# Two expert layers around attention: order of row loads and stores, place of the weight splits, and the treatment of the last expert's two blocks

**Profile.** One profiled execution on the slowest core, in us unless ns is written; L12 is line 12 of the kernel. 1 busy time (PEld: TensorE's weight loads), 2 busy tenths in 40 slices (PEclk: granted clock), 3 DMA queues, 4 the chain that ended last, 5 costly groups with the idle time before them and its releaser, 6 DMA issues. The chain is left out here.

```text
span 1733.9 us, 27294 instructions
## 1 busy us (share of the span) xinstructions
PE 1489.6 (86%) x9793; PEld 1049.3 (61%) x9793; DVE 1090.6 (63%) x2543; ACT 759.7 (44%) x1537; POOL 729.0 (42%) x629
## 2 busy tenths in 40 slices
PE   3357999999946899899998998899963999999996
PEld 2257999999944335345443554343332999999995
DVE  7853555444438888878877888778634455445453
ACT  2313444444413255665564555555632344444441
POOL 3763655555544114302432235030144265555572
PEclk8679999999977699999998999999986999999998
DMA  9435444443143212211222212131013254433341
GB/s 339 158 121 186 99 98 98 98 97 94 19 93 125 75 39 61 89 39 38 66 84 90 60 40 73 57 112 56 27 48 110 98 110 98 98 95 93 95 98 65
DMA packets 129869, 157.78 MB, mean 91 GB/s; under 512 B 15534, under 2 KB 118544, under 8 KB 129627
## 3 DMA queue, kind: packets, MB, share of 16 engines
q1 hardware_dynamic: 103192, 120.94, 22.1%
q0 software_dynamic: 24192, 33.69, 10.1%
q10 hardware_dynamic: 2352, 1.42, 0.3%
HBM read 92.45 MB, written 68.87 MB: 93 GB/s over the span
## 5 line engine op out<-in xcount | busy, mean ns | idle before, releaser
L1073 ACT ACTIVATE PR<-bank 128x512 f32<-128x512 f32 (+1 forms) x608 | 329.1, 575 | 222.1 <-PE bank L1062 131.9
L1002 DVE TENSOR_REDUCE MX<-bank 128x1 f32<-128x512 f32 (+3 forms) x608 | 367.1, 655 | 88.8 <-PE bank L987 46.4
L608 DVE CAST HH<-GE 128x512 fp32r<-128x512 f32 x256 | 118.7, 464 | 335.7 <-ACT GE L565 333.2
L565 ACT ACTIVATE GE<-bank 128x512 f32<-128x512 f32 x256 | 153.5, 600 | 342.6 <-PE bank L512 331.7
L694 POOL DMA_INDIRECT token_sum<-YS,GOAL x120 | 205.6, 1714 | 225.4 <-ACT YS L583 186.0
L525 PE MATMUL bank<-W2H,HH 128*128 128x256 f32 x1024 | 291.2, 284 | 8.4 <-DVE HL L610 8.4
L525 PE MATMUL bank<-W2L,HH 128*128 128x256 f32 x1024 | 291.2, 284 | 0.0
L525 PE MATMUL bank<-W2H,HL 128*128 128x256 f32 x1024 | 290.2, 283 | 0.0
L987 PE MATMUL bank<-STK,STQ 96*128 96x512 bf16 (+3 forms) x768 | 231.4, 347 | 35.9 <-DVE MX L1002 24.7
L1057 PE MATMUL bank<-STQ,STK 99*128 99x512 bf16 (+3 forms) x768 | 229.8, 340 | 21.2 <-ACT PR L1073 9.8
L525 PEld LDWEIGHTS bank<-W2H,HH 128*128 128x128 f32 x1024 | 194.6, 190 | 18.2 <-DVE HL L610 9.7
(11 more groups left out here) (148 smaller groups left out, 2186.3 us busy)
## 6 DMA issues: line engine op xcount, KB each, us to landing
WRAW<-in_L_ffn_w_dram SPq DMA_DIRECT2D x32, 1024.0 KB, 8.8
XR<-expert_rows SPq DMA_DIRECT2D x32, 518.0 KB, 5.1
qk_parts<-PT SPq DMA_DIRECT2D x32, 384.0 KB, 2.7
STQ<-qk_parts SPq DMA_DIRECT2D x192, 64.0 KB, 2.2
STK<-qk_parts SPq DMA_DIRECT2D x180, 64.0 KB, 2.2
expert_rows<-ZERO SPq DMA_DIRECT2D x16, 518.0 KB, 13.7
token_sum<-X SPq DMA_DIRECT2D x8, 1024.0 KB, 11.1
X<-in_L_attn_x_dram SPq DMA_DIRECT2D x4, 1024.0 KB, 13.9
```

Of the source, the lines that this page charges most:

```text
L565: nc.scalar.activation(GE[:, f % 2, :], UP[f % 4][:, :], ACT.Gelu_apprx_tanh).then_inc(s["gelu"], 1)
L608: nc.vector.tensor_copy(HH[:, f % 4, :], GE[:, f % 2, :]).then_inc(s["h_hi"], 1)
L1002: nc.vector.tensor_reduce(rows, o, AX.X, ALU.max).then_inc(at["mx_red"], 1)
L1073: nc.scalar.activation(PR[:, first:first + len(heads), 0:cols], STB[n % 2][:, 0:len(heads) * cols].rearrange("p (h n) -> p h n", n=cols), ...
```

**Starting point.**

| What | Value |
| --- | --- |
| median of 3 runs | 1730.6 us |
| the profiled execution's own time | 1735.65 us |
| span of the profile | 1733.9 us |
| mean granted TensorE clock | 0.93 |
| PE busy | 1489.6 us (86%) |
| DVE busy | 1090.6 us (63%) |
| ACT busy | 759.7 us (44%) |
| POOL busy | 729.0 us (42%) |
| PE in 160 to 490 us (layer 0) | busy throughout, clock 1.00 |
| PE in 1420 to 1680 us (layer 1) | busy throughout, clock 1.00 |
| PE in 1680 to 1734 us | 36.71 us busy of 54, clock 0.86 |

**Reference program.**

```python
def ffn(x, router_w, w1, w2, bias):                 # 4096 tokens, width 256, 8 experts, 1024 hidden
    scores = softmax(xf @ router_w)
    weights, experts = top_k(scores, 2)
    out = 0
    for k in range(2):                              # at most 512 tokens per expert and choice
        y = dispatch(xf, experts[:, k], w1, w2, 512)    # rows gathered, gelu(x @ w1) @ w2, rows added back
        out = out + y * weights[:, k][:, None]
    return out + bias

x = x + 0.5 * ffn(layernorm(x), ...)                # expert layer 0
x = x + attention(layernorm(x), ...)                # causal, 16 heads, 4 batches of 1024
x = x + 0.5 * ffn(layernorm(x), ...)                # expert layer 1
```

**Change tried.** In both layers SyncE queues the next expert's row loads ahead of the stores of x. ScalarE waits for the next expert's weights at column 2 of a block instead of at its start, and splits w1 two columns later. The last block of layer 1 accumulates in banks 6 and 7, so that it no longer waits for banks 0 and 1 to be read. The additions of the block before it are spread over columns 2 to 5 of the last block. Both last gathers read the table of token sums, one right behind the other, and the last block's row numbers are made at column 0.

```diff
@@ ffn_sync
                 weights_sync(sp, s, e + 1)
-                if e == 0:
-                    for b in range(NB) if ph == 0 else (NB - 1,):
-                        start_sync(sp, ph, b)
                 gate(sp, s["goal_link"], 4 * e + 4)
                 gate(sp, s["xe_tp"], 2 * TOPK * e + 2 * TOPK)
                 for k in range(TOPK):
                     row_sync(sp, s, e + 1, k)
+                if e == 0:
+                    for b in range(NB) if ph == 0 else (NB - 1,):
+                        start_sync(sp, ph, b)
...
+        def y_banks(s, last, k):
+            return XTP if s is ff[1] and last and k == TOPK - 1 else Y
...
@@ block_pe
-                    if f == 0 and t % 2 == 0:
+                    if f == 0 and t % 2 == 0 and own is Y:
                         pe.wait_ge(s["y_evac"], 4 * e + 2 * k + t // 2 + 1)
-                    o = Y[t // 2][:, (t % 2) * D:(t % 2 + 1) * D]
+                    o = own[t // 2][:, (t % 2) * D:(t % 2 + 1) * D]
...
@@ block_act
-            if split_next:
-                act.wait_ge(s["w_in"], 32 * e + 64)
...
-                    if split_next:
-                        w1_hi(s, f)
+                if split_next and f == 2:
+                    act.wait_ge(s["w_in"], 32 * e + 64)
+                if split_next and 2 <= f < NF + 2:
+                    w1_hi(s, f - 2)
...
@@ block_dve
-                if f == 5:
+                if f == (0 if last and k else 5):
                     goal_dve(dve, s, e, k)
...
+        def beside_last(dve, ph, f):
+            if ph == 0 and f < 4:
+                attention_low(dve, f)
+            if ph and 2 <= f < 2 + NS:
+                last_dve(dve, 0, [f - 2])
...
-            dve.wait_ge(last["rows"], 16 * NS * (k + 1))
-            for t in range(NS):
...
-                if k == 0 and t % 2 == 1:
-                    dve.wait_ge(last["added"], t + 1)
-                    dve.sem_inc(s["y_evac"], 1)
+            dve.wait_ge(last[f"rows{k}"], 16 * NS)
+            for t in tiles:
...
@@ ffn_pool
             if ph:
                 for k in range(TOPK):
-                    last_pool(pool, k)
+                    last_rows_pool(pool, k)
+                pool.wait_ge(last["copied"], 16 * NB)
+                for k in range(TOPK):
+                    last_out_pool(pool, k)
+                pool.wait_ge(out_done, 16 * NS * TOPK)
                 return
```

More of the change, by code:

```diff
@@ L259, in build @@
                               "up gelu h_hi h_lo down y_evac y_out0 y_out1 y_free0 y_free1 goal_link goal biased begun") for n in range(2)]
-        x_back, last = [sem(f"x_back{b}") for b in range(2)], sems("last", "copied rows added first")
+        x_back, last = [sem(f"x_back{b}") for b in range(2)], sems("last", "copied rows0 rows1 added")
         at = sems("att", "rope_in const qkv qb swap cos sin rot p1 low p2 p3 parts_out0 parts_out1 parts_out2 v_ps vn v stk_in00 stk_in01 stk_in10 stk_in11 "
@@ L499, in turn_at @@
             return NF - 1 if e == 0 and k == 0 else 3
+        def y_banks(s, last, k):
+            return XTP if s is ff[1] and last and k == TOPK - 1 else Y
         def block_pe(pe, s, e, k, last):
             n8 = 2 * NF * e + NF * k
+            own = y_banks(s, last, k)
             pe.wait_ge(s["xe_lo"], 4 * e + 2 * k + 4)
@@ L668, in ffn_dve, with last_dve @@
                 block_dve(dve, s, NE - 1, k, True,
[L669 to L676, removed]
-            dve.wait_ge(s["down"], 4 + 2 * NF * (NE - 1) + NF * (k + 1))
-            dve.wait_ge(last["rows"], 16 * NS * (k + 1))
-            for t in range(NS):
-                ins = nc.vector.scalar_tensor_tensor(LASTR[k][:, t, :], Y[t // 2][:, (t % 2) * D:(t % 2 + 1) * D], WS[:, k, t:t + 1],
-                                                     LASTR[k][:, t, :], ALU.mult, ALU.add)
-                ins.then_inc(last["added"], 1)
-                if k == 0 and t % 2 == 1:
-                    dve.wait_ge(last["added"], t + 1)
-                    dve.sem_inc(s["y_evac"], 1)
+                          beside=(lambda f: beside_last(dve, ph, f)) if k == 1 else None)
+            if ph:
+                last_dve(dve, 1, range(NS))
+        def beside_last(dve, ph, f):
[3 more added lines that the diff above has]
+                last_dve(dve, 0, [f - 2])
+        def last_dve(dve, k, tiles):
+            s, y = ff[1], y_banks(ff[1], True, k)
+            dve.wait_ge(s["down"], 4 + 2 * NF * (NE - 1) + NF * (k + 1))
+            dve.wait_ge(last[f"rows{k}"], 16 * NS)
+            for t in tiles:
+                nc.vector.scalar_tensor_tensor(LASTR[k][:, t, :], y[t // 2][:, (t % 2) * D:(t % 2 + 1) * D], WS[:, k, t:t + 1],
+                                               LASTR[k][:, t, :], ALU.mult, ALU.add).then_inc(last["added"], 1)
         def scatter_pool(pool, ph, e, k):
@@ L697, in scatter_pool, with last_rows_pool, last_out_pool @@
                 ).then_inc(s[f"y_out{k}"], 16)
-        def last_pool(pool, k):
+        def last_rows_pool(pool, k):
             pool.wait_ge(ff[1]["goal"], 2 * (NE - 1) + k + 1)
-            table, n = (out_rows, TOK) if k else (acc[1][:, :], TOK + CAP)
             for t in range(NS):
                 nc.gpsimd.indirect_dma_start(
-                    out=LASTR[k][:, t, :], out_offset=None, in_=table,
+                    out=LASTR[k][:, t, :], out_offset=None, in_=acc[1][:, :],
                     in_offset=bass.IndirectOffsetOnAxis(ap=GOAL[:, k, t:t + 1], axis=0),
-                    bounds_check=n - 1, oob_is_err=False,
-                ).then_inc(last["rows"], 16)
-            pool.wait_ge(last["copied"], 16 * NB)
+                    bounds_check=TOK + CAP - 1, oob_is_err=False,
+                ).then_inc(last[f"rows{k}"], 16)
+        def last_out_pool(pool, k):
             for t in range(NS):
@@ L714, in last_pool @@
                     in_=LASTR[k][:, t, :], in_offset=None, bounds_check=TOK - 1, oob_is_err=False,
-                ).then_inc(out_done if k else last["first"], 16)
-            pool.wait_ge(out_done if k else last["first"], 16 * NS)
+                ).then_inc(out_done, 16)
         def stored_pool(pool, s, e, k):
```

**Effect.** The kernel now needs 1.1% less time.

| | Before | After |
| --- | --- | --- |
| median of the runs | 1730.71 us (4 runs) | 1714.32 us (4 runs, 1713.67 to 1717.73) |
| the profiled execution's own time | 1735.65 us | 1717.73 us |
| its span | 1733.9 us | 1715.9 us |
| mean granted TensorE clock | 0.930 | 0.926 |

The ratio after to before is 0.989, 95% interval 0.9865 to 0.9915. By the medians the kernel is 16.4 us faster, by the two profiled spans 18.0 us. The interval stands for 15 to 23 us; the quotient of the two medians, 0.9905, lies inside it.

What follows compares the result with a forecast made beforehand. TensorE was taken to bound the kernel where the change acts, so only its stalls could be won. 2.3 + 6.5 + 5.0 + 2.6 + 2.0 = 18.4 us off 1730.6 gave about 1712 us, range 1708.5 to 1718.

Steps and rivals of the forecast that it cites:

- The row loads behind the stores: Layer 0's second block: queueing row loads ahead of the stores wins 6.54 us of stall and 2.6 us of slow clock.
- The stores may come later: Layer 0: the stores of x end later, but GpSimd adds to the table only some 20 us after that.
- The wait for the weights: Layer 0's second block: the first gelu no longer waits for the next weights, which saves TensorE a 2.34 us stall.
- The last block: Layer 1: free banks and additions spread over columns 2 to 5 remove TensorE's 5.00 us stall; full clock saves 2.0 us.
- The clock behind the stalls: Behind both long stalls, work at clock 0.58 and 0.59 takes 2.6 and 2.0 us less at full clock.
- The way to the other side: Both layers: rows still land behind stores, GpSimd and VectorE are held up, stalls move: 2 to 5 us added; 0.02 slower.

**Why the prediction was right, and where a term was off.**

The forecast was 1712 us, 18.4 us less than before, as three stalls of TensorE (2.3, 6.5 and 5.0 us) and two stretches of slow clock behind them (2.6 and 2.0 us). Measured were 1714.32 us. The main cause of the gain is that TensorE no longer waits: in layer 0 for rows that were queued behind four stores of x, and in layer 1 for VectorE, which stood waiting 8.18 us for gathered rows ahead of the last block's first split. In the profiles layer 0 ends 12.0 us sooner, where 11.4 were counted, and layer 1 takes 7.05 us less, where 7.0 were counted; attention and the router between them took 1.3 us more. That layer 0 agrees so closely is in part luck: in two other kernels with layer 0 as it was, it ended at 506.13 and 505.95 us instead of 507.89, and against these the gain is 10.1 to 10.3 us.

- **The row loads behind the stores, 6.5 us and 2.6 us of slow clock: right.** Queueing the rows ahead of the stores, and nothing else, made the kernel 0.9945 of its time, and the stall vanished from the trace; the end of layer 0 came 10.1 us sooner, 1.3 us of it because the wait for the weights was shorter in that trace. Before, the first of the two loads, issued at 141.19 us, landed only when the stores were through, at about 150.4, with the DMA engines busy until then. That agrees with the Trainium skill, "DMA: Bandwidth & Descriptors", section "Queues, rings and completion order", by which each DMA engine takes up the descriptors of a ring in their order. Queued ahead of the stores, the first load took 7.8 us to land with the whole change and 5.0 us with the new order alone, against 9.2 before: earlier queueing is most of what was won, and with the whole change the rows came only about 1 us before they were wanted.
- **The stores may come later: right.** They ended at about 150 us; GpSimd's first addition to the table was at 158.52 us, behind its weight splits and not behind the stores. The margin shrank from some 20 us in the old timeline to about 8, as GpSimd came forward with the rest.
- **The wait for the weights, 2.3 us: the mis-sized term.** The forecast took the 2.34 us of one trace as a fixed price. In four traces in which ScalarE still waits for the weights at the start of the block, the stall was 2.34, 1.06, 0 and 0 us, with the loads queued at 127.20, 126.31, 125.14 and 124.94 us. Alone, moving that wait to column 2 shows no gain (ratio 1.0001, 0.9984 to 1.0017): TensorE then waits 9.49 instead of 6.54 us for the rows. Beside the new order of the loads it should remove a stall of 0 to 2.3 us. With both, layer 0 ended 1.9 us sooner than with the order alone, but 0.6 us of that lay ahead of the block in which the edits act, so about 1.3 us is what the two traces show for it.
- **The last block, 5.0 us and 2.0 us of slow clock: right.** With the edits of the last two blocks alone layer 1 took 7.01 us less. With only the last block moved to banks 6 and 7, and the additions still ahead of it, the stall stayed, at 5.32 us: VectorE's order is the cause. That the banks are what allows another order follows from the code, where TensorE would otherwise wait for the additions; no run spread the additions without them. That the rows come just in time for column 2 was right too: VectorE waited 0.24 us for them in one run and not at all in the other.
- **The clock behind the stalls: right.** It read 0.58 and 0.59 in the stretches behind the two long stalls, and 1.00 there afterwards. That agrees with the Trainium skill, "TensorE: Matmul & The Clock Gate", section "What's actually happening": the slow clock is the resting state and activity lifts it. The price was right too: TensorE was busy 2.8 us less in layer 0 from its second block on, and 2.2 us less in layer 1, where 2.6 and 2.0 were counted.
- **The way to the other side** (later stores hold up GpSimd, the stalls only move): it did not happen; behind their first columns, the two layers show no wait of TensorE of any length, and the end from the last additions on kept its length (12.1 us before, 11.9 after).

The 2.0 us between the forecast and the median can't be put down to one cause. The profiled spans differ by 18.0 us, the medians by 16.4, and against the median of 20 later runs of the kernel before, 1734.51 us, the gain would be 20.2. Attention and the router, which run the same instructions in every kernel, took 822.6 to 832.8 us in six profiles, and that alone covers it.

**What to carry to other kernels.**

Here a stall whose cause was the order of a queue was worth its length plus the slow clock behind it, and both could be read from the trace before anything was changed. Of two stalls on one engine the first is worth nothing while the second is set by an absolute time: see what ends each, and take the last away first. Where a buffer wait and an engine's order both stand before an instruction, the one that ends last is the cause, and the other edit may still be needed to make the first possible.

**What was not expected of the hardware.**

The stage that no edit touched scattered most in the six profiles. The windows of attention and the router show it: busy us of PE, PEld, DVE, ACT and POOL, PEclk, DMA share and GB/s, first for the kernel with the last two blocks' edits alone, then with the other banks alone.

```profile
506.10:1328.70 822.60, 692.03 (x4777) 334.56 (x4777) 627.78 (x1433) 429.46 (x817) 243.28 (x186) 0.91 0.23 70
```

```profile
505.95:1338.70 832.75, 700.58 (x4777) 339.67 (x4777) 628.37 (x1433) 429.59 (x817) 242.59 (x186) 0.90 0.23 69
```

The counts are the same, VectorE, ScalarE and GpSimd are busy as long, and TensorE is 8.6 us longer busy at a mean clock of 0.90 instead of 0.91. So most of the difference is matmuls that ran slower. TensorE's clock falls and rises there at other places from run to run: the last router product ahead of layer 1 took, on the chain of waits, 2.94 us in the trace of before and 4.61 us in that of after. What decides where it falls was not tried and stays open. A gain of 2 us can't be read from two single runs of this kernel, nor from one stage of two profiles, since the unedited layers scattered by up to 1.9 us; the stall itself, there in one trace and gone in the other, can be.
